# NF4 table values built from eight straight lines per quarter instead of sixteen picks and fifteen sums

**Trace summary.** The page is one execution under the profiler, slowest core; times in us unless marked ns, Lnnn a source line. Parts: engine busy times, 40 slices in busy tenths (PEclk is TensorE's granted clock), DMA queues, the critical chain, the costliest instruction groups (busy, mean ns, idle before and its releaser), DMA issues.

```text
span 396.3 us, 4568 instructions; the slowest of 8 cores (389.9 to 396.3 us)
## 1 busy us (share of the span) xinstructions
PE 358.6 (90%) x1612; PEld 245.1 (62%) x1612; DVE 292.5 (74%) x419; ACT 167.8 (42%) x274; POOL 182.1 (46%) x153
## 2 busy tenths in 40 slices
PE   0396999999999989999989999989599999999896
PEld 0374766655555545455534467867487878887676
DVE  3595355488888898888899929788688353679875
ACT  1193333475666536664654744522043332124210
POOL 0164000014776866676676797947240130056440
PEclk9999899999999999999999999999699999999999
DMA  7927000320160202020170010500002000000023
GB/s 159 329 96 200 13 1 2 108 54 0 39 228 2 53 0 54 2 54 0 26 240 1 2 53 1 212 2 1 0 2 106 2 2 0 0 2 0 0 81 132
DMA packets 8086, 22.34 MB, mean 56 GB/s; under 512 B 1280, under 2 KB 1792, under 8 KB 7168
## 3 DMA queue, kind: packets, MB, share of 16 engines
q1 hardware_dynamic: 8064, 22.05, 18.1%
HBM read 15.76 MB, written 2.10 MB: 45 GB/s over the span
## 4 chain that ended last, share of the span: by engine, by line
PE 34%; issue 27%; POOL 24%; DVE 7%; DMA 3%; SPq 1%; ACT 1%; POOLq 0%; DVEq 0%
POOL nf_w L1323 17%; PE fill L384 14%; PE scores L384 11%; DMA raw_qk<-in_w_qk 3%; PE pv_ps L452 2%; POOL total L1355 2%; PE scores L436 2%; DVE vec_split L1050 1%; POOL a_sb L1295 1%; POOL wp L1327 1%; POOL vs L1311 1%; POOL wkv L1300 1%; DVE centred_t L1041 1%; PE pv_ps L570 1%; SPq L322 1%
## 5 line engine op out<-in xcount | busy, mean ns | idle before, releaser
L773 ACT ACTIVATE probs<-scores,neg_max 128x1024 f32<-128x1024 f32 x64 | 71.4, 1116 | 87.3 <-DVE neg_max L916 87.0
L916 DVE TENSOR_REDUCE neg_max<-scores 128x1 f32<-128x1024 f32 x64 | 76.2, 1214 | 17.2 <-PE scores L436 16.6
L436 PE MATMUL scores<-qq,kk 128*128 128x512 f32 x256 | 73.5, 410 | 3.0 <-DMA kk<-kk 2.2
L1323 POOL TENSOR_TENSOR nf_w<-nf_w,nf_pick 128x512 f32<-128x512 f32 x60 | 76.1, 1293 | 0.0
L436 PEld LDWEIGHTS scores<-qq,kk 128*128 128x128 f32 x256 | 45.3, 188 | 36.8 <-ACT probs L773 15.5
L452 PE MATMUL pv_ps<-probs,vs 128*64 128x512 f32 x256 | 62.0, 605 | 5.0 <-POOL vs L1311 4.5
L1311 POOL TENSOR_TENSOR vs<-v_sb,inv_sum 128x128 f32<-128x128 f32 x32 | 12.8, 400 | 95.5 <-DVE inv_sum L1007 95.5
L384 PE MATMUL fill<-xn,wqk 128*128 128x512 f32 x168 | 44.2, 404 | 2.2 <-ACT xn L758 2.2
L929 DVE TENSOR_SCALAR nf_pick<-nf_q 128x512 f32<-128x512 int32 x60 | 39.6, 707 | 0.3
L384 PEld LDWEIGHTS fill<-xn,wqk 128*128 128x128 f32 x168 | 32.6, 195 | 10.9 <-issue 3.3
L452 PEld LDWEIGHTS pv_ps<-probs,vs 128*64 128x64 f32 x256 | 15.5, 136 | 35.5 <-issue 23.9
(11 more groups left out here) (173 smaller groups left out, 565.6 us busy)
## 6 DMA issues: line engine op xcount, KB each, us to landing
kk<-kk SPq DMA_DIRECT2D x16, 256.0 KB, 3.7
x_in<-in_x SPq DMA_DIRECT2D x8, 256.0 KB, 6.8
raw_qk<-in_w_qk SPq DMA_DIRECT2D x4, 512.0 KB, 13.1
wkv_raw<-in_w_kv SPq DMA_DIRECT2D x1, 2048.0 KB, 10.5
x_res<-in_x SPq DMA_DIRECT2D x4, 512.0 KB, 6.5
out<-tok SPq DMA_DIRECT2D x7, 256.0 KB, 2.0
raw_v<-in_w_v SPq DMA_DIRECT2D x1, 1024.0 KB, 12.2
raw_p<-in_w_proj SPq DMA_DIRECT2D x1, 1024.0 KB, 7.8
```

The lines of the kernel that those rows point to most:

```text
L436: mm = pe.matmul(s_ps[h][:, cols(half)], kk[:, h, part, s * P:(s + 1) * P], qq[:, pair % 2, h, cols(half)], start=(part == HI), stop=(part ...
L773: nc.scalar.activation(probs[:, k % 2, h, :], s_ps[h][:, :], ACT.Exp, bias=neg_max[:, k % 2, h:h + 1], accum_out=row_sum[:, k % 2, h:h + 1 ...
L916: nc.vector.tensor_reduce(neg_max[:, k % 2, h:h + 1], s_ps[h][:, :], AX_X, ALU.max, negate=True)\
L1323: nc.gpsimd.tensor_tensor(part, part, nf4_pick[:, add % 4, :], ALU.add).then_inc(nf4_added, 1)
```

**Timings so far.**

| what | value |
|---|---|
| time, median of 3 runs | 396.25 us (396.05 to 397.04) |
| the profiled execution | span 396.3 us on core 1, its slowest; all cores 389.9 to 396.3 us |
| TensorE busy | 358.6 us (90%) |
| VectorE busy | 292.5 us (74%) |
| ScalarE busy | 167.8 us (42%) |
| GpSimd busy | 182.1 us (46%) |

**Reference program.**

```python
NF4_TABLE = [-1.0, -0.696, -0.525, -0.395, -0.284, -0.185, -0.091, 0.0,
             0.080, 0.161, 0.246, 0.338, 0.441, 0.563, 0.723, 1.0]    # shortened here
w_lora = (NF4_TABLE[qidx].reshape(-1, 64) * scales[:, None]).reshape(512, 512)
out = (x @ w_lora.T) @ W.T
```

**Modification.** The table is written as a sum of a concave and a convex part, as min and max of straight lines through neighbouring levels. Per quarter GpSimd makes eight lines, (index - first) * slope, and VectorE folds them: running min of the A lines in the quarter itself, running max of the B lines in a buffer `upper`, and a last fold that joins both. Two lines and two folds stand in each unit from 5 on, the folds one unit behind; lines end in unit 20, folds in unit 22.

```diff
+NF4_LINES = ((6, "A"), (8, "B"), (4, "A"), (10, "B"), (2, "A"), (12, "B"), (0, "A"), (14, "B"))
+NF4_SLOT = (None, 3, 0, 1, 2, 0, 1, 2)
+PIECES = len(NF4_LINES)
+NF4_SLOPE = tuple(float(np.float32(NF4[first + 1] - NF4[first])) for first, _ in NF4_LINES)
+NF4_TOTAL = PIECES * CH
+NF4_PER_UNIT, NF4_FIRST_UNIT = 2, 5
+def nf4_steps(k):
+    at = (k - NF4_FIRST_UNIT) * NF4_PER_UNIT
+    return range(max(at, 0), max(0, min(at + NF4_PER_UNIT, NF4_TOTAL)))
+def nf4_folds(k):
+    at = (k - NF4_FIRST_UNIT - 1) * NF4_PER_UNIT - 1
+    return range(max(at, 0), max(0, min(at + NF4_PER_UNIT, NF4_TOTAL)))
...
-            def nf4_step(step):
...
-                    dve.wait_ge(nf4_added, add - 3)
-                dst = nf4_w[:, quarter, :] if level == 0 else nf4_pick[:, add % 4, :]
-                nc.vector.tensor_scalar(dst, nf4_q[:, quarter, :], float(level), NF4[level], ALU.is_equal, ALU.mult)\
-                    .then_inc(nf4_picked, 1)
+            def nf4_fold(step):
+                c, j = step // PIECES, step % PIECES
+                if step == 0:
+                    dve.wait_ge(nf4_zero_set, 1)
+                table = nf4_w[:, c, :]
+                upper = nf4_line[:, NF4_SLOT[1], :]
+                if j == PIECES - 1:
+                    dve.wait_ge(nf4_folded, step)
+                    nc.vector.scalar_tensor_tensor(out=table, in0=table, scalar=0.0, in1=upper, op0=ALU.min, op1=ALU.add)\
+                        .then_inc(nf4_folded, 1)
+                    return
+                first, part = NF4_LINES[j + 1]
+                line = nf4_line[:, NF4_SLOT[j + 1], :]
+                dve.wait_ge(nf4_lined, PIECES * c + j + 2)
+                if part == "B":
+                    if j > 0:
+                        dve.wait_ge(nf4_folded, step - 1)
+                    before = nf4_zero[:, 0:1].to_broadcast([P, C]) if j == 0 else upper
+                    ins = nc.vector.scalar_tensor_tensor(out=upper, in0=line, scalar=NF4[first], in1=before, op0=ALU.add, op1=ALU.max)
+                else:
+                    if j > 1:
+                        dve.wait_ge(nf4_folded, step - 1)
+                    ins = nc.vector.scalar_tensor_tensor(out=table, in0=line, scalar=NF4[first], in1=table, op0=ALU.add, op1=ALU.min)
+                ins.then_inc(nf4_folded, 1)
...
-                for step in NF4_STEPS.get(k, ()):
-                    nf4_step(step)
+                for step in nf4_folds(k):
+                    nf4_fold(step)
...
+            def nf4_line_of(step):
+                c, j = step // PIECES, step % PIECES
+                first, slope = NF4_LINES[j][0], NF4_SLOPE[j]
+                if NF4_LINES[j] == (6, "A"):
+                    first = 7
...
+                if j == 1 and c > 0:
+                    pool.wait_ge(nf4_folded, PIECES * c)
+                elif 2 <= j <= 4 and c > 0:
+                    pool.wait_ge(nf4_folded, PIECES * (c - 1) + j + 3)
+                elif j > 4:
+                    pool.wait_ge(nf4_folded, PIECES * c + j - 3)
+                dst = nf4_w[:, c, :] if NF4_SLOT[j] is None else nf4_line[:, NF4_SLOT[j], :]
+                nc.gpsimd.tensor_scalar(dst, nf4_q[:, c, :], -float(first), slope, ALU.add, ALU.mult).then_inc(nf4_lined, 1)
...
-                for step in NF4_STEPS.get(k, ()):
...
-                    nc.gpsimd.tensor_tensor(part, part, nf4_pick[:, add % 4, :], ALU.add).then_inc(nf4_added, 1)
+                for step in nf4_steps(k):
+                    nf4_line_of(step)
...
-            pool.wait_ge(nf4_added, NF4_ADDS)
             sums(0, False)
...
             pool.wait_ge(nf4_scale_loaded, 16)
+            pool.wait_ge(nf4_folded, NF4_TOTAL)
```

More of the change, by code:

```diff
@@ L194, in program @@
         ones = place("ones", 192, [P, P], F32R)
-        nf4_pick = place("nf4_pick", 193, [P, 4, C])
+        nf4_line = place("nf4_line", 193, [P, 4, C])
         bk_rows = place("bk_rows", 193, [P, C])
@@ L220, in program @@
         neg_half = small("neg_half", [P, CH])
+        nf4_zero = small("nf4_zero", [P, 1])
         nf4_scale = small("nf4_scale", [P, CH, C // NF4_BLOCK])
@@ L270, in program @@
         a_last = sem("a_last")
-        nf4_picked, nf4_added, nf4_scaled = sem("nf4_picked"), sem("nf4_added"), sem("nf4_scaled")
+        nf4_lined, nf4_folded, nf4_scaled, nf4_zero_set = (sem(n) for n in ("nf4_lined", "nf4_folded", "nf4_scaled", "nf4_zero_set"))
         w_summed, wkv_hi, wkv_split = (sem(n) for n in ("w_summed", "wkv_hi", "wkv_split"))
@@ L354, in _ @@
                 sp.dma_start(x_res[:, i, :], x[:, i, :]).then_inc(res_loaded[i], 16)
-            sp.wait_ge(nf4_added, NF4_ADDS)
+            sp.wait_ge(nf4_folded, NF4_TOTAL)
             sp.dma_start(bk_rows[:, :], b_k1.partition_broadcast(P)).then_inc(rows1_loaded, 16)
@@ L917, in maximum @@
                     .then_inc(max_ready[h], 1)
-            def nf4_step(step):
-                level, quarter = step // CH, step % CH
+            def nf4_fold(step):
+                c, j = step // PIECES, step % PIECES
                 if step == 0:
-                    dve.wait_ge(nf4_q_loaded, 16)
-                add = step - CH
-                if add >= 4:
-                    dve.wait_ge(nf4_added, add - 3)
-                dst = nf4_w[:, quarter, :] if level == 0 else nf4_pick[:, add % 4, :]
-                nc.vector.tensor_scalar(dst, nf4_q[:, quarter, :], float(level), NF4[level], ALU.is_equal, ALU.mult)\
-                    .then_inc(nf4_picked, 1)
+                    dve.wait_ge(nf4_zero_set, 1)
[19 more added lines that the diff above has]
+                ins.then_inc(nf4_folded, 1)
             def w_sum(half, c):
@@ L952, in _ @@
             nc.vector.memset(neg_half[:, :], -0.5).then_inc(const_made, 1)
+            nc.vector.memset(nf4_zero[:, :], 0.0).then_inc(nf4_zero_set, 1)
             for i in range(CH):
@@ L1296, in attention_lo @@
                                         a_sb[:, HI, pair, cols(half)].bitcast(F32), ALU.subtract).then_inc(a_done, 1)
+            def nf4_line_of(step):
[4 more added lines that the diff above has]
+                if step == 0:
+                    pool.wait_ge(nf4_q_loaded, 16)
+                if j == 1 and c > 0:
[6 more added lines that the diff above has]
+                nc.gpsimd.tensor_scalar(dst, nf4_q[:, c, :], -float(first), slope, ALU.add, ALU.mult).then_inc(nf4_lined, 1)
             def w_lo(c):
```

**Predicted.** TensorE was taken as nearly full, busy 86.28 of 90.00 us. 2 to 3 us back late, about 1 from earlier maxima, 1 to 2 lost: about 2 us off, 394.3 us, between 390.5 and 397.8 us.

**Effect.** Run time went down by 1.0%.

The changed kernel takes 393.26 us (393.06 to 393.62, 4 runs) against 396.61 us for the kernel before (396.05 to 397.04, 4 runs): a ratio of 0.9899, 95% interval 0.9866 to 0.9931. Executions in which one die ran at a lower clock are left out of every time and ratio here.

The account below looks back on a forecast made before the run.

Parts of the forecast that it names:

- the late gain: Late units: NF4 work ends in unit 22 instead of 31, giving 2 to 3 us back.
- the 2.1 us that TensorE showed as idle after 202 us: End of the attention loop: most of TensorE's 2.1 us idle after 202 us should go.
- GpSimd's last sum: Late units: this sum, 1.3 us, no longer stands ahead of the weight splits, counted as gain.
- the middle of the loop: Units before the late ones: about 1 us gained from earlier maxima, 1 to 2 us lost to three round trips.
- gain about 1.3 us, mostly slack: Units without late scaled values behind an evacuation: about 1.3 us gained, mostly slack, though the maxima then start earlier.
- earlier maxima: Units where VectorE's maxima start earlier: about 1 us gained in all.
- three round trips: Units 10, 14, 18: each holds VectorE for about one line, estimated 1 us, part hidden; 1 to 2 us lost in all.

**Why the prediction was right, and where its sum was not.**

**The main cause.** The kernel became faster because VectorE no longer has NF4 picks in the last units of the attention loop, where GpSimd's sums held them. From one unit's first value product to the next's, units 25 to 30 together take 25.77 us, where they took 28.93: 3.16 of the 3.26 us that the loop gained. In those units TensorE has no query or key tile left to fill, so it needs as little as 3.9 us, and VectorE's chain (two maxima 2.33 us, picks, centring 1.27, reciprocal 0.15) set the length. In unit 26 two picks took 2.49 us, and TensorE waited 1.73 us for the scaled values behind them. The kernel before with only the picks and sums of units 25 to 31 left out took 393.3 us and gained 3.01 us in the same units: nearly the measured gain, with 12 of 64 picks and 12 of 60 sums.

**It was holding, not number.** With all the picks kept and only GpSimd's sums left out, the kernel took 389.5 us, 7 us less than before; the 60 picks took 414 to 429 ns, and every unit from 5 to 23 took 5.31 us, where the longest had taken 6.38. In the kernel before, 24 of the 60 picks met a sum, or a weight or attention split that GpSimd made behind its sums, and took 0.63 to 1.52 us; the other 36 took 0.41 to 0.43 us. No pick had to wait for its buffer (free for 1.4 us or more), and no sum was still running when the scaled values were due (GpSimd had been idle for 0.44 us or more), so the time went into the picks themselves. The Trainium skill, "SBUF — State Buffer", section "SBUF: two separate sides", calls the ports that both engines share "an **exclusive lock**, not a bandwidth split"; the trace agrees: a pick that began beside a sum or split ended 0.28 to 0.29 us after it did, and maxima that read PSUM took the same 1.2 us with and without a sum beside them.

**Right: the late gain, and the place it was looked for.** The forecast put 2 to 3 us back in the late units, because the NF4 work ends in unit 22 instead of 31; it was 3.16 us. It took most of this from the 2.1 us that TensorE showed as idle after 202 us, which was too little; why that row shows less than the distances between value products was not taken apart (it starts at a fixed time, and ends of matmuls are modelled). The rest came from GpSimd's last sum, which was worth nothing, so that the size came so near was in part luck.

**Wrong: GpSimd's last sum.** The forecast counted its 1.3 us, ahead of the weight splits, towards the gain. The first sum of the tokens came 8.56 us after the last unit's value products before (231.07 to 239.63 us) and 8.51 us after the change (226.64 to 235.15 us): nothing was won, because GpSimd then stood idle for 2.8 us before that sum, until VectorE's tokens came, where it had been 1.8 us.

**Wrong: the middle of the loop, twice, and the two errors cancelled by luck.** The step that failed had seen that three picks took 2.69 us while GpSimd worked and 1.10 us while it rested, but it said that units without an evacuation "gain about 1.3 us, mostly slack", with about 1 us in all from earlier maxima, and that three round trips cost 1 to 2 us (a round trip: a quarter's last fold, the line that may overwrite `upper` only then, the next quarter's first fold). The gain was larger than that: without the round trips, by a second buffer for the upper part, units 10 to 24 took 81.35 us, 2.60 less than the 83.95 before. Unit 16 alone went from 6.38 to 5.38 us. The picks stretched by sums had not been slack; they passed their delay on to the maxima of the unit after, a unit with an evacuation, where the forecast expected nothing to be saved. The round trips cost more: 2.50 us, the difference between 83.85 us with the one buffer and 81.35 with two. A line is cheap, 0.62 us where 1 us was estimated, and each trip idles VectorE for only 0.73 to 0.74 us, but it stands in a unit with an evacuation, directly ahead of the reciprocal, and was paid about in full: 0.55, 0.82 and 0.82 us in units 10, 14 and 18, most of the rest in units 11 to 13. So the middle gave 0.10 us in all, where the forecast had it lose 0 to 1 us, and the change won only its late part.

**Where work was saved for nothing.** 55.4 us of GpSimd's work and 15.1 us of VectorE's are gone, and 3.35 us of time. (VectorE lost 64 picks, the four of the first level among them; the forecast counted the 60 that had a sum.) GpSimd's sums counted through the picks that they held, and hardly by their own length. The loop had at least 7.7 us to give, as the kernel with its sums left out shows (4.80 in units 10 to 24, 2.95 in 25 to 30); two buffers leave 2.20 us of it in the middle (81.35 against 79.15 us). The folds stand there: 29 of the 32 took the 0.68 to 0.69 us that the forecast gave them, and three, in units 7, 13 and 21, took 1.1 to 1.5 us beside one of GpSimd's splits. The longest units left with two buffers, 14 (6.23 us) and 22 (5.62 us), come directly behind two of these three; that points to held folds, but no run took them away.

**How far place counts.** With two buffers and the same lines and folds begun in unit 14 instead of 5, the kernel took 394.1 us: units 25 to 30 took 29.32 us, 3.55 more than with the folds done early, while units 10 to 24 took 80.62 us, 0.73 less than that and 3.33 less than before. I had expected 395 to 396 us, having left out that gain of the middle.

**What to carry to other kernels.**

Before pricing work on VectorE, look whether its operations on SBUF get longer beside GpSimd (0.42 us against up to 1.52 us for the picks here): then the other engine's load can be the price, and not the count of operations. Put side work where the busiest engine has its longest units, and end it before its units become short. When a buffer is reused across two engines, look for the operation that must wait for the last reader: a second buffer took out 2.50 us, where three idle times of 0.73 us each were all that pointed to it.

**What the runs showed that I had not expected.**

- GpSimd's one-input operation on 128x512 took 618 ns where its two-input sum took 1293 ns. The Trainium skill, "GPSIMD Engine Reference", section "Engine selection", has GpSimd about half as fast as VectorE for two inputs, and says that one input "is roughly line-rate": the trace agrees for two inputs (1293 ns against 0.68 us on VectorE), while with one input VectorE was still ahead (0.42 us for a pick alone).
- A fold, which reads two tiles of SBUF, is held too: 1.48 us beside GpSimd's split of the attention output, 0.68 to 0.69 us alone. Whether a line would hold one is not shown: every line ran while VectorE took its maxima from PSUM or stood idle, and none met a fold.
- The cores of one execution reach the first scaled values 42.4 to 48.3 us after their first transfer is issued, in the kernel before; why was not looked at. That spread is larger than the change, and it largely decides which core is the slowest (core 1, the latest, in the kernel before); the intervals between units were the same on the cores within some hundredths of a microsecond in most units.
